# Layer 0 attention: maximum tiles, rows and sums in a ring of three PSUM banks

### What does this kernel compute?

```python
attn = jnp.einsum('bqd,bkd->bqk', q * scale, k)
...
attn = attn + rel_h[..., :, None] + rel_w[..., None, :]
attn = attn.reshape(B * NUM_HEADS, hw, hw)
attn = jax.nn.softmax(attn, axis=-1)
out = jnp.einsum('bqk,bkd->bqd', attn, v)
```

### What does the change do?

Maximum tiles of all half blocks but the first, maximum rows and sums of layer 0 take banks 4, 5 and 7 in turn, in TensorE's order of issue; each waits for whoever read the item three places before it. Tiles start two units earlier (`LEAD = 2`): units 0 to 5 make the last 24 tiles of the next half block, units 6 and 7 the first 8 of the one after it, so every unit has four. The next one after the first half block is the exception: its 32 tiles are spread over units 0 to 5. One tile follows each head's two score products. VectorE now reduces a unit's tiles before it adds the unit's exponentials, and the reciprocal is cut in four, one in each of units 3 to 6. Layer 1 keeps its order.

```diff
+        def maxima_in(hb, v):
+            ahead, at = (hb + 1, v + LEAD) if v < PER_HALF - LEAD else (hb + 2, v + LEAD - PER_HALF)
+            if ahead >= BLOCKS:
+                return []
+            if ahead == 1:
+                at, per_half = v, PER_HALF - LEAD
+            else:
+                per_half = PER_HALF
+            return [(ahead, i) for i in range(pieces(ahead) * at // per_half, pieces(ahead) * (at + 1) // per_half)]
+
+        ring = [("rows", 0, 0)]
+        for hb in range(BLOCKS):
+            for v in range(PER_HALF):
+                tiles = [("max",) + piece for piece in maxima_in(hb, v)]
+                rows = [("rows", hb + 1, 0)] if v == ROWS_AT[0] and hb + 1 < BLOCKS else []
+                totals = [("sums", hb - 1, 0)] if v == 1 and hb else []
+                ring += tiles[0:1] + tiles[1:2] + rows + tiles[2:4] + totals + tiles[4:]
+        RING = [4, 5, 7]
...
+        CUTS_AT = {3: [0], 4: [1], 5: [2], 6: [3]}
...
         VectorE, for each unit v of half block hb:
                         if layer == 0:
+                            for ahead, i in maxima_in(hb, v):
+                                maxima(ahead, [i])
+                                if i == pieces(ahead) - 1:
+                                    merge(ahead)
                             accumulate(hb, v)
+                            if hb > first_block:
+                                for cut in CUTS_AT.get(v, []):
+                                    reciprocals(hb - 1, CUTS[0], [cut])
+                            continue
...
         TensorE:
+                def bank_free(item):
+                    kind, hb, i = ring_before(item) or ("none", 0, 0)
+                    if kind == "max":
+                        pe.wait_ge(max_done, max_before(hb) + i + 1)
+                    if kind == "rows":
+                        pe.wait_ge(nmax_act, 2 * (hb + 1))
+                    if kind == "sums":
+                        pe.wait_ge(sums_copied, hb + 1)
...
+                def full_unit(c, u):
...
+                    for pair in range(2):
+                        for j in range(2):
+                            if after[0] < KC:
+                                scores(*after, pair, (j,))
+                            tile(2 * pair + j)
+                        if pair == 0 and v == ROWS_AT[0] and hb + 1 < BLOCKS:
+                            maxima_rows(hb + 1)
+                    weighted(c, u)
+                    if v == 1 and hb:
+                        totals(hb - 1)
+                    for n in range(4, len(some)):
+                        tile(n)
```

More of the change, by code:

```diff
@@ L476, in build @@
         SUMS_AT = [2, 2]
-        TILE_UNITS = [6]
+        LEAD = 2
         PIECES_TO = [0, 5, 10, 15, 16, 16]
@@ L485, in pieces_at @@
         def pieces_at(hb, v):
[L489 to L492, removed]
+            return range(PIECES_TO[v], PIECES_TO[v + 1])
         def exp_tile(layer, c, u):
@@ L508, in build, with ring_bank, sums_bank, ring_before @@
         PER_HALF1 = U[1] // HALF
+        def maxima_in(hb, v):
[15 more added lines that the diff above has]
+        RING = [4, 5, 7]
+        ring_at = {item: n for n, item in enumerate(ring)}
+        def ring_bank(item):
+            return RING[ring_at[item] % len(RING)]
+        def sums_bank(hb):
+            return ring_bank(("sums", hb, 0)) if hb < BLOCKS - 1 else 7
+        def ring_before(item):
+            return ring[ring_at[item] - len(RING)] if ring_at[item] >= len(RING) else None
         def adds_of(hb):
@@ L539, in normalised_before, with inverted_before @@
             return (BLOCKS - 1 + TAIL_CUTS) * (hb // BLOCKS) + hb % BLOCKS
+        CUTS_AT = {3: [0], 4: [1], 5: [2], 6: [3]}
+        CUTS = [len(CUTS_AT), 1]
+        def inverted_before(hb):
+            return ((BLOCKS - 1) * CUTS[0] + TAIL_CUTS) * (hb // BLOCKS) + hb % BLOCKS * CUTS[hb // BLOCKS]
         EARLY_TILES = (NT // HALF - 1) * G
@@ L555, in piece_place @@
             if hb < BLOCKS:
-                return i // HALF, i % HALF * BANK, (i % HALF + 1) * BANK, 4 + i % 2
+                return i // HALF, i % HALF * BANK, (i % HALF + 1) * BANK, ring_bank(("max", hb, i))
             return i, 0, T, 4 + i % 2
@@ L926, in normalise @@
                     for i in range(cuts):
-                        pool.wait_ge(inverted, normalised_before(hb) + i + 1)
+                        parts = CUTS[layer] if cuts == 1 else 1
+                        pool.wait_ge(inverted, inverted_before(hb) + parts * (i + 1))
                         at_half = hb % HALF * BANK + i * n
@@ L1163, in copy_rows @@
                             act.wait_ge(b_in[c % 2], placed(B_DMAS, layer, c))
-                    rows = 1 if layer == 0 else D
+                    rows, bank = (1, ring_bank(("rows", hb, 0))) if layer == 0 else (D, 4)
                     for g in (2 * pair, 2 * pair + 1)[:2 - layer]:
                         last = act.activation(QB[layer][c % 2][D:D + rows, g, half * BANK:(half + 1) * BANK],
-                                              PS[D * g:D * g + rows, 4, :], ACT.Copy)
+                                              PS[D * g:D * g + rows, bank, :], ACT.Copy)
                     last.then_inc(nmax_act, 1)
@@ L1214, in copy_sums @@
                     buffers_free(hb)
-                    act.activation(norm_buffers(hb)[0][:, :], PS[:, 7, :], ACT.Copy).then_inc(sums_copied, 1)
+                    act.activation(norm_buffers(hb)[0][:, :], PS[:, sums_bank(hb), :], ACT.Copy).then_inc(sums_copied, 1)
                 act.activation(warm[:, :], ones[:, 0:1], ACT.Exp)
@@ L1381, in maxima @@
                         dve.wait_ge(max_psum, max_before(hb) + i + 1)
+                        if 1 < hb < BLOCKS and i < HALF:
+                            dve.wait_ge(max_merged, hb - 1)
                         if hb == 0:
@@ L1396, in merge, with reciprocals @@
                     dve.tensor_tensor(dst, nmax_part[:, 0], nmax_part[:, 1], ALU.min).then_inc(max_merged, 1)
-                def reciprocals(hb, cuts):
+                def reciprocals(hb, cuts, some):
                     dve.wait_ge(sums_copied, hb + 1)
                     n, sums = BANK // cuts, norm_buffers(hb)[0]
-                    for i in range(cuts):
+                    for i in some:
                         dve.reciprocal(sums[:, i * n:(i + 1) * n], sums[:, i * n:(i + 1) * n]).then_inc(inverted, 1)
@@ L1440, in _ @@
                         if layer == 0:
+                            for ahead, i in maxima_in(hb, v):
+                                maxima(ahead, [i])
+                                if i == pieces(ahead) - 1:
+                                    merge(ahead)
                             accumulate(hb, v)
+                            if hb > first_block:
+                                for cut in CUTS_AT.get(v, []):
+                                    reciprocals(hb - 1, CUTS[0], [cut])
+                            continue
                         if hb + 1 < end_block:
                             maxima(hb + 1, pieces_at(hb + 1, v))
-                            if layer == 0 and v == TILE_UNITS[0] - 1:
-                                merge(hb + 1)
-                            if layer and v == ROWS_AT[1]:
+                            if v == ROWS_AT[1]:
                                 copy_rows(hb + 1)
-                        if v == ROWS_AT[layer] and hb > first_block:
-                            reciprocals(hb - 1, 1)
-                reciprocals(end_block - 1, TAIL_CUTS)
+                        if v == ROWS_AT[1] and hb > first_block:
+                            reciprocals(hb - 1, 1, range(1))
+                reciprocals(end_block - 1, TAIL_CUTS, range(TAIL_CUTS))
                 m = moes[layer]
@@ L1774, in max_piece @@
                             pe.wait_ge(max_done, number - 2)
+                    elif layer == 0:
+                        bank_free(("max", hb, i))
                     else:
@@ L1777, in max_piece @@
                             pe.wait_ge(nmax_act, 2 * hb)
-                            if layer:
-                                pe.wait_ge(nmax_dve, 2 * (hb - BLOCKS))
+                            pe.wait_ge(nmax_dve, 2 * (hb - BLOCKS))
                         pe.wait_ge(max_done, number if i == 0 else number - 1)
@@ L1793, in maxima_rows @@
                         pe.wait_ge(max_done, max_before(hb + 1))
+                    bank = 4
+                    if layer == 0:
+                        bank_free(("rows", hb, 0))
+                        bank = ring_bank(("rows", hb, 0))
                     for n in range(NT // HALF):
@@ L1796, in maxima_rows @@
                             c, column = hb // HALF % KC, NT * g + hb % HALF * (NT // HALF) + n
-                            last = pe.matmul(PS[D * g:D * g + D, 4, n * P:(n + 1) * P],
+                            last = pe.matmul(PS[D * g:D * g + D, bank, n * P:(n + 1) * P],
```

(48 more changed lines are left out.)

### Where does the old version spend its time?

One profiled execution on the slowest core, in us unless ns is written; L12 is line 12 of the kernel. 1 busy time (PEld: TensorE's weight loads), 2 busy tenths in 40 slices (PEclk: granted clock), 3 DMA queues, 4 the chain that ended last, 5 costly groups with the idle time before them and its releaser, 6 DMA issues.

```text
span 1063.0 us, 14309 instructions
## 1 busy us (share of the span) xinstructions
PE 983.2 (92%) x4756; PEld 637.0 (60%) x4757; DVE 544.9 (51%) x945; ACT 322.9 (30%) x482; POOL 510.8 (48%) x375
## 2 busy tenths in 40 slices
PE   6998999999998899999598989879898999999998
PEld 3755454555455666666446656458676777777764
DVE  4466677888766455555466677783121222222224
ACT  2524545545542122222324545151111111111100
POOL 5614767776660122221443667565577766700014
PEclk9999999999999999999899999979998999999999
DMA  8679607100027375511336200503867777731015
GB/s 314 159 199 332 155 1 165 34 1 1 2 90 261 104 265 189 196 59 45 103 106 153 60 2 1 222 1 119 304 239 261 258 252 266 252 118 45 15 48 153
DMA packets 52492, 147.42 MB, mean 139 GB/s; under 512 B 7153, under 2 KB 26105, under 8 KB 52184
## 3 DMA queue, kind: packets, MB, share of 16 engines
q1 hardware_dynamic: 37080, 80.00, 24.5%
q0 software_dynamic: 15360, 66.73, 18.4%
HBM read 87.78 MB, written 29.03 MB: 110 GB/s over the span
## 4 chain that ended last, share of the span: by engine, by line
PE 65%; DVE 12%; POOL 10%; DMA 6%; issue 4%; ACT 3%; DVEq 0%; SPq 0%; ACTq 0%; POOLq 0%
PE PS L2017 14%; PE PS L2039 8%; POOL raw L990 6%; PE PS L1783 6%; PE PS L1834 5%; PE PS L1693 5%; PE PS L1976 5%; DMA raw<-in_Wg_r 4%; DVE nmax_part L1388 4%; PE PS L1815 3%; PE PS L1922 3%; PE PS L2065 3%; PE PS L1817 3%; POOL Wgu L988 2%; DVE exp_acc L1420 2%
## 5 line engine op out<-in xcount | busy, mean ns | idle before, releaser
L1188 ACT ACTIVATE expS<-PS 128x1024 f32<-128x1024 f32 (+3 forms) x156 | 135.5, 877 | 117.3 <-PE PS L1817 113.6
L918 POOL TENSOR_TENSOR exp_acc<-exp_acc,expS 128x512 f32<-128x512 f32 (+1 forms) x65 | 124.9, 1921 | 47.4 <-ACT expS L1188 46.4
L2039 PE MATMUL PS<-Wd,hidT 128*128 x414 | 141.3, 486 | 1.7 <-DVE hidT L1580 1.0
L1388 DVE TENSOR_REDUCE nmax_part<-PS 128x1 f32<-128x512 f32 x160 | 103.7, 684 | 44.7 <-PE PS L1783 44.0
L1815 PE MATMUL PS<-QA,KS 128*128 128x512 f32 (+3 forms) x312 | 114.4, 372 | 5.4 <-ACT QB L1166 4.8
L1783 PE MATMUL PS<-KS,QA 128*128 128x512 f32 (+2 forms) x288 | 109.7, 426 | 9.8 <-DVE nmax L1388 5.2
L1817 PE MATMUL PS<-QB,KS 128*128 128x512 f32 (+3 forms) x312 | 109.9, 358 | 0.0
L2039 PEld LDWEIGHTS PS<-Wd,hidT 128*128 128x128 f32 x414 | 77.9, 189 | 48.4 <-issue 2.7
L2017 PE MATMUL PS<-Wgu,xbT_high 128*128 x207 | 90.8, 439 | 11.1 <-DMA Wgu_low<-raw 7.5
L2017 PE MATMUL PS<-Wgu,xbT 128*128 x276 | 97.4, 490 | 1.7 <-ACT xbT L1285 1.7
L1783 PEld LDWEIGHTS PS<-KS,QA 128*128 128x128 f32 x288 | 52.0, 187 | 76.3 <-DVE nmax_part L1388 44.4
(11 more groups left out here) (195 smaller groups left out, 1611.4 us busy)
## 6 DMA issues: line engine op xcount, KB each, us to landing
Wgu_low<-raw POOLq DMA_DIRECT2D x15, 1152.0 KB, 6.0
Wgu<-in_Wgu SPq DMA_DIRECT2D x8, 1152.0 KB, 5.7
raw<-in_Wu_r POOLq DMA_DIRECT2D x8, 1152.0 KB, 7.2
Wd<-in_Wd_r POOLq DMA_DIRECT2D x8, 1152.0 KB, 9.2
raw<-in_Wg_r POOLq DMA_DIRECT2D x7, 1152.0 KB, 8.8
part_rows<-parts SPq DMA_DIRECT2D x2, 3072.0 KB, 17.6
Wd<-in_Wd SPq DMA_DIRECT2D x8, 576.0 KB, 7.7
block_rows_in<-zero_src SPq DMA_DIRECT2D x1, 4416.0 KB, 15.2
```

Source lines behind the costliest of these rows:

```text
L918: last = pool.tensor_tensor(acc, older, exp_tile(0, c, u)[:, pair, heads], ALU.add)
L1188: act.activation(exp_tile(layer, c, unit)[:, pair, :].rearrange("p (b n) -> p b n", b=2)[:, :, lo:hi], PS[:, 2 * pair:2 * pair + 2, lo:hi] ...
L1388: dve.tensor_reduce(dst, src, axis=AX.XY if hb == 0 else AX.X, op=ALU.max, negate=True).then_inc(max_done, 1)
L2039: last = pe.matmul(PS[:, 7, 0:C], hidT[layer][:, par, i, :], Wd[layer][:, bass.ds(s, 1), i, :], start=i == 0, stop=i == m.IC - 1)
```

### How long did it take before?

| what | value |
|---|---|
| time, median of 3 runs | 1069.12 us (1068.67 to 1069.47) |
| span of the profiled execution | 1063.0 us |
| TensorE (PE) busy | 983.2 us, 92% |
| VectorE (DVE) busy | 544.9 us, 51% |
| GpSimd (POOL) busy | 510.8 us, 48% |
| ScalarE (ACT) busy | 322.9 us, 30% |

### What was predicted before the run?

It took the exchange of maximum tiles through two banks in layer 0's attention as the bound: five half blocks at 3.6 us, at most 18 us, less 3 us for losses, giving 1054 us, 8 times in 10 between 1047 and 1062 us.

### What happened to the run time?

Faster: a run takes 1.6% less time than it did.

The changed kernel takes 1052.18 us (median of 4 runs, 1051.15 to 1054.98), against 1069.3 us for the kernel before beside it: a ratio of 0.9836, with a 95% interval of 0.9817 to 0.9855. That is 17.1 us less, and faster by more than 0.2%.

What follows compares the result with a forecast made beforehand.

Steps and rivals of the forecast that it cites:

- no engine fills the 38.25 us of a half block: Layer 0's attention: in a half block of 38.25 us VectorE is busy 31.12 us, GpSimd 27.33, ScalarE 19.96.
- the exchange of tiles through two banks: Layer 0's attention: TensorE's loads waited 26.2 us for VectorE's maxima, VectorE 21.5 us for TensorE's tiles, in three half blocks.
- The floor: Layer 0's attention: TensorE needs eight units of 3.03 us, 32 tiles of 0.25 us and 2.3 us: 34.6 us.
- Five half blocks at 3.6 us each, or 18 us at most: Layer 0's attention: most that the change gives, over the five half blocks that carry tiles, 160 tiles in all.
- the path: Layer 0's attention: all of the at most 18 us gain shortens the kernel, since the rest waits for this stage.
- The 3 us that it took off: Layer 0's attention: gain lost to VectorE lagging and to tiles stalled at boundaries by the rows' bank, 3 us for both.
- VectorE's lag: Units with the reciprocal's quarters: VectorE, 31.1 us busy or 90% of 34.6 us, falls behind and TensorE waits again.
- the bank held by the rows: Half block boundaries: rows' bank is held until ScalarE has copied both pairs, which can stall a tile; no separate size.
- VectorE's work as fixed at 31.1 us: Layer 0's attention: all arithmetic is kept, and VectorE's 31.1 us would be 90% of a 34.6 us half block.
- The sum of 1054 us: Whole kernel: predicted time after the at most 18 us gain, less 3 us for expected losses.
- The other side: Layer 0's attention: held banks in one shared ring stall TensorE some 4.5 us per half block; about 1073 us; slower 0.06.

### Why the time came out as forecast, and which steps failed

**The main cause.** The time fell by 17.1 us, from 1069.3 to 1052.18 us, because TensorE stopped waiting for VectorE's maxima in layer 0's attention. The weight loads' waits for them came to 26.2 us in three half blocks before and are gone from the list of waits after. Part of such a wait runs beside products, so it is more than the time lost: a half block fell from 38.24 to 34.48 us. In the profiled pair the whole stage ends 16.25 us earlier.

What brought this about is that VectorE now keeps up in every unit, and two parts of the change carry most of it. With the tiles put back into six units a half block took 37.5 us and the kernel 1065.2 us; with VectorE's additions put back ahead of the tiles, 38.1 us and 1066.9 us. Cutting the reciprocal was worth 0.95 us of a half block (1058.6 us with it whole), one tile per two products 1.4 us (1058.1 us with two together), and the third bank nothing (1053.6 us with two banks). These shares come to far more than the 3.8 us of a half block, so the parts need each other. The two main parts do not do it by themselves: spreading alone took 1084.9 us, and spreading with the new order, on two banks, with pairs of tiles and a whole reciprocal, 1084.9 us too. VectorE's longest absence from the tiles does not explain the losses by itself: with the reciprocal whole it is 4.0 us (an addition and the reciprocal) and a half block loses 0.95 us, with the additions first 4.3 us (the merge, a quarter of the reciprocal and an addition) and it loses 3.6 us.

**What bounds it.** The prediction said that no engine fills the 38.25 us of a half block, and left TensorE out, whose row reads 36.73 us; the same products show as busy for 34.06 us in the changed kernel, so the 36.73 us are not all work. It put the lost time down to the exchange of tiles through two banks, each engine waiting for the other. The waits were the right ones, but two banks by themselves were not the reason: with the changed kernel's tiles in two banks TensorE's loads waited 2.9 us in about three half blocks, and the half block stayed at 34.4 us. They cost time with uneven work: with the tiles in six units of the otherwise changed kernel a half block took 41.9 us on two banks and 37.5 us on three.

**The floor.** The prediction worked out 34.6 us for a half block that TensorE alone limits, from bare units of 3.03 us and 0.25 us for a tile. Measured: 34.42 to 34.49 us, and 3.98 us for a unit with four tiles, or 0.24 us for a tile.

**Five half blocks at 3.6 us each, or 18 us at most,** was its gain. The sum was near, the shares were not. The three full half blocks gave 3.81, 3.75 and 3.80 us and the one with 24 tiles 4.27 us, but the first gave 0.6 us. It makes 40 tiles, in its first six units five or six each. There VectorE is busy 33.42 of 39 us (99 to 138 us), and TensorE's loads still waited 8.3 us for maxima between 98 and 137 us, 10.8 us before. So the step that had every half block with tiles gain alike failed. Nor did quite all of the gain lie on the path: of the 16.25 us of the stage 13.6 were left at the end of the profiled pair.

**The 3 us that it took off** for VectorE's lag and the bank held by the rows were the right size for the wrong place. In the full half blocks the lag cost nothing, and the held bank 0.43 us at each boundary; the missing 3.0 us are those of the first half block. That the two sizes agree is luck.

**What it left out** is the largest step that failed. The prediction took VectorE's work as fixed at 31.1 us and did not price the new order of tiles and additions. VectorE's additions went from 1.13 to 0.81 us each, as they are held by GpSimd's for less time; with the old order in the otherwise changed kernel they took 1.37 us, VectorE was busy 35.2 us of a half block instead of 30.0, and nearly the whole gain was gone. (The order needs single tiles for that: with two together they took 1.39 us.) The sum of 1054 us rests on the spreading and on the bank; with the spreading alone the kernel took 1084.9 us. So the number came out near for reasons that are in part not the prediction's.

**The other side,** a slower kernel at 1073 us from banks held in one ring, did not come about: with rows and sums in the ring the half block took 34.5 us, with them in a bank of their own 34.4 us. Its sum does not hold as worded either: 4.5 us in each of five half blocks beyond what is saved would make 1092 us, and 1073 us come out only if 4.5 us is the whole cost of a half block. No row gave that size; the measured wait for the held bank is 0.43 us.

**What stays open.** No smaller set of parts that brings the whole gain was found, beyond leaving out the third bank; spreading with the new order and the quarters alone was not run, nor was the new order alone. With most of GpSimd's additions left out, a half block of spreading alone took 38.96 us instead of 40.63 us, both with the granted clock at 1.00. So the collision with GpSimd explains 1.7 us of the 6.1 us by which it is longer than the changed kernel's; how the rest divides among the whole reciprocal, the pairs of tiles and the two banks is open. That GpSimd's hold is all that the old order costs is not shown either. Nor do these runs give one measure of VectorE's work that foretells what a half block loses.

### What carries over to other kernels?

When one engine feeds another through a few buffers, compare their work unit by unit, not over the stage: here VectorE had 31 us of work in 38 us, and still stopped TensorE in each unit with five or six tiles, or behind a long instruction. Spread the pieces evenly, cut the long instruction, and only then count buffers. Expect to need these together, as spreading alone made this kernel slower. A third buffer was worth 4.4 us of a half block while the work was uneven, and nothing once it was even. An instruction's place among the others of its engine can change its duration, so read the durations of all its copies (0.68 to 2.73 us here), not one of them.

### What did the runs show of the hardware?

VectorE's additions of two operands in SBUF (128x512, fp32) take 0.68 us when GpSimd stands still. Begun while GpSimd adds, they last until GpSimd's instruction has ended, and 0.55 us more: up to 2.73 us. In three half blocks of each kernel here every held addition ended 0.54 to 0.56 us after GpSimd's. Even the merge of 16 columns went from 0.17 to 2.32 us, ending 0.03 us after GpSimd's instruction. It holds in the other direction too: in the changed kernel GpSimd's addition of 1024 columns takes 2.81 us on average, against 2.38 us before, and GpSimd is busy 29.35 us of a half block instead of 27.33. Reductions from PSUM (0.62 to 0.69 us for 512 columns) and reciprocals (0.89 to 0.95 us for 128 columns, 3.34 us for 512) kept their durations in all these kernels. The Trainium skill, in "SBUF — State Buffer", section "SBUF: two separate sides", says that VectorE and GpSimd share one pair of ports as an exclusive lock, which the first comer holds for its whole instruction, and that VectorE takes part in this with two SBUF inputs. This case's traces agree: 0.68 us alone, up to 2.73 us when GpSimd came first, and 2.81 us for GpSimd's addition where VectorE came first.

TensorE's clock: in the kernel of spreading and order alone TensorE stood for 4.07 us in a half block; within that stand the granted clock fell from 1.00 to 0.50, the lower of its two levels (1.2 instead of 2.4 GHz), and it stayed there from 216.4 to 223.2 us. Shorter waits went either way. Between 140 and 270 us three other kernels have ten waits of 2.02 to 2.06 us: spreading alone, the same with GpSimd cut short, and third bank and spreading undone. Behind six of them the clock read 0.50 for 3.4 us, behind four it stayed at 1.00, and each of the three kernels has both. In the changed kernel, which stands 0.43 us at each boundary, it was 1.00 in every half block from 138 to 272 us.
